# Moving one dense expert's down products and the routing tables in a routed vision-tower kernel

## The diff under test

Two of the three blocks of expert 1's down products (`OUT_BANKS[0:2]`) leave the last tile and run ahead of the first one, in banks 4 and 7; the second of them stands behind the transposes of the first sorted rows. The third stays late. The last two `gate_up` calls now run ahead of expert 0's down products. The rounding of expert 1's down weights on ScalarE and its remainder on GpSimd come ahead of the first tile; the first tile's own weights are split in a new order around it. `tables` runs on VectorE after the first `window_mean`, without the two copies into `repeat`, which stay where they were because their space is still in use earlier.

```diff
             def late_down(j):
-                pe.wait_ge(*{2: (rows_split, SLOT_TILES), 0: (tile_silu, SLOT_TILES), 1: (tile_hidden, SLOT_TILES)}[j])
+                pe.wait_ge(tile_hidden, SLOT_TILES)
                 down(1, j, LATE_BANK[j])
...
-            for n in range(1, FQ + 2):
+            for n in range(1, DENSE * FQ):
                 gate_up(n % FQ, n)
...
             for i, (j, b) in enumerate(OUT_BANKS):
                 pe.wait_ge(acc_done, i + 1)
                 down(0, j, b)
-            gate_up(2, FQ + 2)
-            gate_up(3, FQ + 3)
-            rows_turn(0)
+            for i, (j, b) in enumerate(OUT_BANKS[0:2]):
+                pe.wait_ge(acc_done, RT + i + 1)
+                if i:
+                    rows_turn(0)
+                down(1, j, b)
             for s in range(SLOT_TILES):
                 tile_gate_up(s)
...
-                if s + 1 == SLOT_TILES:
-                    late_down(2)
                 hidden_turn(s)
             give_back(SLOT_TILES - 2)
-            late_down(0)
             tile_out(SLOT_TILES - 1)
             add_repeated()
             late_down(1)
# ScalarE
             for n in (FQ, FQ + 1):
                 silu(n)
                 hidden_hi(n)
+                down_hi(1, 2 * (n - FQ))
+                down_hi(1, 2 * (n - FQ) + 1)
             tile_weights_hi(0, 0)
+            silu(FQ + 2)
             tile_weights_hi(0, 1)
-            silu(FQ + 2)
-            tile_weights_hi(0, 2)
             hidden_hi(FQ + 2)
             silu(FQ + 3)
+            tile_weights_hi(0, 2)
+            hidden_hi(FQ + 3)
+            tile_weights_hi(0, 3)
             rows_hi_copy(0)
-            tile_weights_hi(0, 3)
-            hidden_hi(FQ + 3)
...
-                if s == 0:
-                    for q in range(FQ):
-                        down_hi(1, q)
# GpSimd
-            way_back(0)
             for q in range(FQ):
                 down_lo(1, q)
-            for s in range(1, SLOT_TILES):
+            for s in range(SLOT_TILES):
                 way_back(s)
# VectorE
             window_mean(0)
+            dve.wait_ge(con_in, 32)
+            tables()
...
             local_moments(1)
-            tables()
+            repeat_table()
...
-            for i, (j, b) in enumerate(OUT_BANKS):
-                accumulate(0, j, b)
             tile_weights_lo(0, 0)
+            hidden(FQ + 2)
             tile_weights_lo(0, 1)
-            hidden(FQ + 2)
-            tile_weights_lo(0, 2)
             hidden_lo(FQ + 2)
             hidden(FQ + 3)
+            hidden_lo(FQ + 3)
+            accumulate(0, 2, 4)
+            tile_weights_lo(0, 2)
+            accumulate(0, 0, 7)
+            tile_weights_lo(0, 3)
+            accumulate(0, 1, 2)
+            accumulate(1, 2, 4)
             rows_lo(0)
-            tile_weights_lo(0, 3)
-            hidden_lo(FQ + 3)
+            accumulate(1, 0, 7)
...
-            accumulate(1, 2, LATE_BANK[2])
-            accumulate(1, 0, LATE_BANK[0])
             out_lo(SLOT_TILES - 1)
             accumulate(1, 1, LATE_BANK[1])
```

More of the change, by code:

```diff
@@ L79 @@
 SUM_BANK = {2: 4, 0: 7, 1: 2}
-LATE_BANK = {2: 3, 0: 0, 1: 1}
+LATE_BANK = {1: 1}
 QKV = {"qkv_cls": (7, (0,)), "qkv0": (0, (1, 2)), "qkv1": (1, (3, 4)), "qkv_pool": (4, (5,))}
@@ L1029, in give_back @@
                 if s == 0:
-                    pe.wait_ge(acc_done, 2 * RT)
+                    pe.wait_ge(acc_done, 2 * RT + 2)
                 for j, _ in OUT_BANKS:
@@ L1731, in _, with repeat_table @@
             dve.memset(mhalf[:, :], -0.5).then_inc(init_done, 1)
+            def repeat_table():
+                dve.tensor_copy(repeat[:, B:P], ident[:, B:P]).then_inc(repeat_done, 1)
+                dve.tensor_copy(repeat[:, 0:B], ident[:, B - 1:B].broadcast_to([P, B])).then_inc(repeat_done, 1)
             def tables():
                 dve.wait_ge(tables_done, TABLES - 2)
-                dve.tensor_copy(repeat[:, B:P], ident[:, B:P]).then_inc(repeat_done, 1)
-                dve.tensor_copy(repeat[:, 0:B], ident[:, B - 1:B].broadcast_to([P, B])).then_inc(repeat_done, 1)
                 dve.tensor_scalar(ahead_of[:, :], token_row[:, 0:P], pid[:, 0:1], None, ALU.is_gt).then_inc(tables_done, 1)
```

## The program it belongs to

```python
router_logits = x_flat @ gate_w
router_probs = jax.nn.softmax(router_logits, axis=-1)
top_k_probs, top_k_idx = jax.lax.top_k(router_probs, 2)
top_k_probs = top_k_probs / jnp.sum(top_k_probs, axis=-1, keepdims=True)
gate_up = jnp.einsum('nd,edh->enh', x_flat, gate_up_w)          # 8 experts, 256 -> 2*512
hidden = jax.nn.silu(gate_up[..., :512]) * gate_up[..., 512:]
expert_out = jnp.einsum('enf,efd->end', hidden, down_w)         # 512 -> 256
output = jnp.sum(take(expert_out, top_k_idx) * top_k_probs, axis=1)
```

## Where the time went without the edit

| what | us |
|---|---|
| median of 3 runs (lowest to highest) | 225.28 (224.77 to 229.29) |
| the profiled execution's own time | 226.11 |
| its span in the profile | 224.3 |
| TensorE busy | 202.4 (90%) |
| VectorE busy | 145.9 (65%) |
| ScalarE busy | 114.8 (51%) |
| TensorE's wait for the first tile of sorted rows | 3.9 |
| TensorE's wait for the class token's weighted values (L1946 to L761) | 2.1 |

### One profiled run, no edit

The page is one execution under the profiler, slowest core; times in us unless marked ns, Lnnn a source line. Parts: engine busy times, 40 slices in busy tenths (PEclk is TensorE's granted clock), DMA queues, the critical chain, the costliest instruction groups (busy, mean ns, idle before and its releaser), DMA issues.

```text
span 224.3 us, 3585 instructions
## 1 busy us (share of the span) xinstructions
PE 202.4 (90%) x1192; PEld 177.1 (79%) x1192; DVE 145.9 (65%) x339; ACT 114.8 (51%) x248; POOL 79.3 (35%) x105
## 2 busy tenths in 40 slices
PE   1899999999999989969879999937899999999992
PEld 1898989897988768748668898935688888888892
DVE  1565955647999978664974289643696666666222
ACT  3664294735245545325324374524697777777110
POOL 3037093655451412652276506402272222221200
PEclk9999999999999999997999999995899999999999
DMA  6999992000950000000000003948549997841002
GB/s 218 336 378 365 320 328 77 3 0 3 344 218 0 0 3 0 0 1 3 0 0 0 3 1 107 358 171 306 232 127 415 369 315 287 322 122 64 0 3 70
DMA packets 10063, 32.92 MB, mean 147 GB/s; under 512 B 1191, under 2 KB 5629, under 8 KB 8381
## 3 DMA queue, kind: packets, MB, share of 16 engines
q1 hardware_dynamic: 7848, 29.40, 36.9%
q10 hardware_dynamic: 1908, 2.50, 3.5%
q0 software_dynamic: 288, 0.79, 0.9%
HBM read 30.18 MB, written 2.51 MB: 146 GB/s over the span
## 4 chain that ended last, share of the span: by engine, by line
PE 60%; DVE 19%; DMA 7%; issue 4%; POOL 3%; ACT 3%; SPq 2%; ACTq 0%; DVEq 0%
PE bank L1003 14%; PE bank L554 10%; PE bank L1021 8%; PE bank L631 6%; DMA expert_rows<-pe_rows,dest_row 3%; PE bank L1033 3%; DMA raw<-xb 3%; POOL expert_rows L1558 2%; PE bank L855 2%; PE bank L1012 2%; PE bank L966 2%; PE bank L578 2%; DVE split L1753 2%; PE bank L864 1%; DVE stats L1634 1%
## 5 line engine op out<-in xcount | busy, mean ns | idle before, releaser
L1003 PE MATMUL bank<-split 128*128 128x512 f32 x120 | 32.8, 425 | 0.9 <-DVE split L2088 0.9
L1565 POOL TENSOR_SCALAR split<-token_row,window 128x384 fp32r<-128x384 f32 x10 | 13.4, 1341 | 44.8 <-PE bank L1033 36.5
L1003 PEld LDWEIGHTS bank<-split 128*128 128x128 f32 x120 | 23.3, 202 | 6.5 <-DVE split L2088 1.3
L554 PE MATMUL bank<-split 128*128 128x256 f32 (+1 forms) x225 | 28.3, 284 | 0.2
L554 PEld LDWEIGHTS bank<-split 128*128 128x128 f32 (+1 forms) x225 | 27.5, 191 | 0.8 <-DVE split L1755 0.6
L631 PE MATMUL bank<-split 128*128 128x512 f32 x108 | 26.5, 397 | 0.0
L1484 POOL TENSOR_TENSOR rstd<-veps,mhalf 128x1 f32<-128x1 f32 (+2 forms) x17 | 14.3, 844 | 27.4 <-DVE veps L1641 27.3
L631 PEld LDWEIGHTS bank<-split 128*128 128x128 f32 x108 | 19.8, 188 | 3.9
L2081 DVE TENSOR_TENSOR split<-raw,split 128x512 fp32r<-128x512 f32 x24 | 16.6, 730 | 6.6 <-ACT split L1380 6.6
L1156 ACT ACTIVATE kv_rows<-bank,rstd 128x512 f32<-128x512 f32 x18 | 12.0, 688 | 10.1 <-PE bank L631 9.3
L1504 POOL TENSOR_TENSOR window<-window,pe_rows 128x256 f32<-128x256 f32 x14 | 12.9, 921 | 8.6 <-ACT pe_rows L1094 8.1
(11 more groups left out here) (259 smaller groups left out, 424.9 us busy)
## 6 DMA issues: line engine op xcount, KB each, us to landing
raw<-ffn_w SPq DMA_DIRECT2D x6, 1024.0 KB, 5.6
kv_rows<-ffn_w SPq DMA_DIRECT2D x4, 1024.0 KB
raw<-xa SPq DMA_DIRECT2D x5, 768.0 KB
raw<-ffn_w SPq DMA_DIRECT2D x2, 1536.0 KB, 8.2
raw<-ffn_w SPq DMA_DIRECT2D x6, 512.0 KB, 5.1
kv_rows<-ffn_w SPq DMA_DIRECT2D x4, 512.0 KB, 6.3
tok<-tok_w SPq DMA_DIRECT2D x1, 1536.0 KB, 12.9
expert_rows<-zero_row SPq DMA_DIRECT2D x1, 1290.0 KB, 13.4
```

The lines of the kernel that those rows point to most:

```text
L554: mm = pe.matmul(bank[b][:, 0:C], xs[0:n, g % 2, px, a:a + P], cws[0:n, pw, k, :], start=(k == 0 and m == 0), stop=(k == len(KCH) - 1 and ...
L1003: mm = pe.matmul(bank[half][:, :], xst[:, s % 2, px, c * P:(c + 1) * P], aws[:, piece, pw, :], start=(c == 0 and m == 0), stop=(c == CC - ...
L1565: pool.tensor_scalar(back[:, s % 2, :], token_row[:, :], xr[:, s % ROW_RING, ROW_TOKEN:ROW_TOKEN + 1], None, ALU.is_equal).then_inc(back_d ...
```

## Timing with the edit

The edit saved 2.7% of the run time.

The changed kernel takes 218.45 us (median, 217.85 to 219.60) against 225.03 us before (223.95 to 229.29): the ratio is 0.973, with a 95% interval of 0.967 to 0.979.

The account below looks back on a forecast made before the run. TensorE was taken to bound the kernel from the first sorted tile on, with two waits counting ahead of it. The sum 2.1 + 1.2 + 2.9 + 1.7 - 0.5 = 7.4 us gave 217.9 us, from 215.5 to 221.0.

Parts of the forecast that it names:

- The tables' wait, 2.1 us: Class token's stage: TensorE waits for values whose scores start only behind VectorE's tables; moving the tables gains 2.1 us.
- the clock behind it, 1.2 us: Without that wait TensorE's clock, which fell to 0.63 at 102 to 105 us, stays up: 1.2 us gained.
- VectorE's idle time of 3.48 us: Idle time ahead of 51.47 us, into which the tables' 3.0 us fit and should cost nothing.
- The end, 2.9 us: Two blocks of 1.44 us leave the last tile, where each stood in the chain: the end comes 2.9 us sooner.
- The first tile, 1.7 us of clock: First sorted tile and neighbours lose about 3.3 us at half clock; a shorter fall gives half, 1.7 us, back.
- 0.5 us for the second block: Second block, between transposes and first tile's products where TensorE idled 0.9 us, adds 0.5 us.
- the first block fits into the wait: The first moved block of 1.44 us fits into TensorE's 3.95 us wait for sorted rows.
- The way to the other side: Clock falls as long, second block delays first tile 2 us, class token's clock gains nothing: 222.3 us; within 2% 0.12, slower 0.02.

Follow-up runs that it names:

- the kernel with 16 fillers: The kernel before with 16 products of a constant put into TensorE's wait for sorted rows, nothing else changed: 226.57 us, ratio 1.005.

## Review

### Why the prediction was right, but for the size of one term

The prediction was 217.9 us, between 215.5 and 221.0; measured were 218.45 us. Its sum of gains was 7.4 us; the medians give 6.6 us, the two traces 8.4 us. That the total came within 0.6 us is in part luck: one term was 1.4 us too small by the traces, and the traces lie further apart than the medians.

- **The main cause.** About two thirds of the gain come from TensorE's wait for the sorted rows, where two blocks of down products now run: with this and the new order of the weight splits, but the tables at their old place, the kernel was 5.1 us faster (ratio 0.977). They leave the end, and they keep TensorE's clock up for the first sorted tile, whose products take 2.76 us instead of 5.50 (granted clock 1.00 instead of 0.51). The remaining third is the tables, which alone made the kernel 2.8 us faster (ratio 0.988).
- **The tables' wait, 2.1 us, and the clock behind it, 1.2 us: right.** The prediction took the scores' start to hang on the tables alone, and the gain to be bounded by the values that the scores weight. The scores started at 92.83 instead of 95.47 us, TensorE's 2.1 us wait is gone, and the clock behind it is 1.00 instead of 0.63 to 0.83. That fall is not in every execution, as the last section shows. Between the start of this stage and the attention products 3.1 us are gained, against 3.3 predicted.
- **That the tables would fit into VectorE's idle time of 3.48 us: right, for less than assumed.** They took 1.5 us there and not 3.0; the next moments start at 51.18 us as soon as ScalarE has copied their rows.
- **The end, 2.9 us: right in kind, 2.64 us in size.** With the blocks put back and a filler in the wait, the end took 10.07 us, as in the kernel before, against 7.43 us in the changed kernel. Some 0.2 us are missing: one `give_back` step takes 0.91 us instead of 0.71, now that no block stands ahead of it.
- **The first tile, 1.7 us of clock less 0.5 us for the second block: the term that was mis-sized.** The prediction saw that some 1.6 us of idle time would stay (1.45 and 0.18 us did) and concluded that the clock would still fall, for a shorter time. It did not fall: 1.00 through the wait and the first tile. The second block added 0.3 us between the start of the transposes and the first products (1.84 against 1.52). From the transposes to the end of that tile's products 2.4 us were gained, and 0.2 us over the following tiles, where 1.2 us had been predicted. That the products in the wait are what holds the clock is shown from both sides. With 22 of the 24 moved products left out it fell to 0.50 and the first tile took 5.0 us again, and the kernel gained nothing from the saved work. With 8 products of a constant put into the wait of the kernel before, the first tile took 3.02 us and the kernel was 1.8 us faster. The Trainium skill, "TensorE: Matmul & The Clock Gate", section "What's actually happening", says that the throttled state is the default and that activity releases it; these traces agree (0.50 with the wait almost empty, 1.00 with it filled).
- **That the first block fits into the wait: right, by 0.18 us.** It ended at 148.56 us and the transposes began at 148.74. The prediction did not see why it was so close. The split of the first tile's first weights took 2.97 us on VectorE, while GpSimd ran four subtractions that the change had put there, and the first block had to wait 1.45 us for what VectorE did behind it. It cost nothing because the rows landed only then: GpSimd, which waits for the same rows, started on them at 148.74 us too.
- **The way to the other side,** a clock that falls as long as before so that the second block delays the first tile, did not come about: the clock stayed at 1.00 and the second block ran in 1.43 us.

Not settled is why the filler of 8 products gave 1.8 us where the first tile's products won 2.5, and why the two traces are 0.3 us apart already ahead of the class token's stage. Waits for later tiles' rows (0.8 to 1.5 us in all) stand in three of the five traces in which the two blocks ran late, and in none of the three in which they, or what was left of them, ran early; whether moving the blocks keeps these waits away as well, no run here separates.

### What to carry to other kernels

A wait of several microseconds on TensorE can cost twice, as here: 3.9 us of wait, and behind it first products of 5.50 us instead of 2.76. So a block of work taken from a place where it stands in the chain pays twice in such a wait, even if it pushes into the work behind it by some tenths; price it by the slow products behind the wait as well, and by how much idle time is left. A vector step whose result is needed only much later belongs where its engine idles, but look first at which other engine it will meet there.

### What the runs showed of the hardware

GpSimd held VectorE up, in both kernels. In the kernel before, GpSimd ran three subtractions of 128x512 (3.73 us in all) while VectorE made the tables; the rows of that tensor's two last steps (line, engine, operation, least, median and greatest ns, start) and GpSimd's timeline are:

```profile
L1744 DVE TENSOR_SCALAR bound<-bound x1: 1278/1278/1278, 93.0 to 93.0; 128x64 f32<-128x64 f32 x1
L1746 DVE SCALAR_TENSOR_TENSOR bound<-con,bound x1: 1220/1220/1220, 94.3 to 94.3; 128x64 f32<-128x64 f32 x1
```

```profile
92.97 3.73 POOL L1542 TENSOR_TENSOR split<-raw,split 128x512 fp32r<-128x512 f32 x3
```

The same two steps took 195 and 227 ns at their new place, so 2.1 us of the tables' 3.0 were this. GpSimd lost nothing: its three subtractions take 3.73 us in the changed kernel too, where no tables run beside them. In the changed kernel the wait came back elsewhere: GpSimd's timeline has its four subtractions under the 2.97 us step of VectorE, which took 0.68 us for the next piece. In the three other kernels with this order that step took 2.82 to 2.96 us.

```profile
140.19 2.83 POOL L1546 TENSOR_TENSOR split<-raw,split 128x256 fp32r<-128x256 f32 x4
```

The Trainium skill, "SBUF — State Buffer", section "SBUF: two separate sides", calls the port pair that the two engines share an exclusive lock, held for a whole instruction; the first case agrees, with some 1.0 us more in each step where one GpSimd instruction takes 1.24 (3.73 us for three). In the second the step ended 0.55 us behind the last of the four, as if it had waited for all of them.

The same wait does not always bring the clock down. Behind the wait of 2.1 us in the class token's stage it fell to 0.83 and 0.63 in the kernel before, but stayed at 1.00 in the trace of the kernel with 16 fillers, which is the same up to there. Windows of the two, before first:

```profile
98.66:101.90 3.24, 3.21 (x15) 2.45 (x16) 1.04 (x4) 0.94 (x2) 1.49 (x3) 0.83 0.01 3
```

```profile
98.80:102.00 3.20, 3.16 (x19) 2.61 (x20) 1.45 (x5) 0.94 (x2) 1.50 (x3) 1.00 0.01 3
```

Of the four traces that have this wait three show the fall. From the first product behind the wait to the attention products they take 6.4 to 6.8 us; the one without the fall takes 5.4, and so does the changed kernel, which has no such wait. So the 1 us of clock that the tables gave back is not lost in every execution of the kernel before. Of the 32 executions of that kernel that the experiments' ratios take in, 18 had a mean granted clock of 0.98 or more and took 225.6 us in the median; the other 14, down to 0.967, took 226.8. The Trainium skill, "TensorE: Matmul & The Clock Gate", section "What's actually happening", calls the number of slow products at a kernel's start run-variable; here it is the fall behind a wait that varies from trace to trace (0.83 and 0.63 against 1.00).
